# A two-block FFN kernel: reordering VectorE's work in u's pairs, one block fetch per pair, and another order for the last group and its layer norm

**Profiler page.** One profiled execution on the slowest core, in us unless ns is written; L12 is line 12 of the kernel. 1 busy time (PEld: TensorE's weight loads), 2 busy tenths in 40 slices (PEclk: granted clock), 3 DMA queues, 4 the chain that ended last, 5 costly groups with the idle time before them and its releaser, 6 DMA issues.

```text
span 2564.6 us, 33542 instructions; the slowest of 8 cores (2548.8 to 2564.6 us)
## 1 busy us (share of the span) xinstructions
PE 2465.6 (96%) x12042; PEld 1122.5 (44%) x12280; DVE 1286.7 (50%) x1570; ACT 581.0 (23%) x903; POOL 253.3 (10%) x440
## 2 busy tenths in 40 slices
PE   7999999899999999999999998999999999999995
PEld 2444444344444444444444433444444444444442
DVE  2565556674343344433438776653343453433377
ACT  3333433431111111111111244311111111111111
POOL 2000002200000000000000122100000000000000
PEclk9999999999999999999999999999999999999998
DMA  9563556735545565455474677435545745445662
GB/s 156 89 93 58 98 132 95 103 58 107 100 86 106 101 145 107 87 102 106 86 165 83 148 114 105 70 81 106 104 85 107 155 91 107 88 102 107 135 124 74
DMA packets 126416, 267.35 MB, mean 104 GB/s; under 512 B 9392, under 2 KB 66864, under 8 KB 125744
## 3 DMA queue, kind: packets, MB, share of 16 engines
q0 software_dynamic: 87104, 205.55, 47.3%
q1 hardware_dynamic: 39152, 59.64, 7.3%
HBM read 442.36 MB, written 28.31 MB: 184 GB/s over the span
## 4 chain that ended last, share of the span: by engine, by line
PE 88%; DMA 4%; DVE 4%; issue 3%; ACT 1%; POOL 0%; DVEq 0%; ACTq 0%; POOLq 0%
PE PS L802 61%; PE PS L761 9%; PE PS L829 5%; PE PS L645 5%; PE PS L609 3%; DMA PB<-w 2%; PE PS L626 2%; PE PS L723 1%; DMA R<-wT 1%; DMA PB<-w3p 1%; PE PS L617 1%; DVE R L1270 1%; DVE R L905 0%; PE PS L689 0%; PE PS L655 0%
## 5 line engine op out<-in xcount | busy, mean ns | idle before, releaser
L802 PE MATMUL PS<-R,PB 128*128 128x512 bf16 x5248 | 1159.4, 379 | 7.2 <-DVE TMPA L1068 1.4
L802 PEld LDWEIGHTS PS<-R,PB 128*128 128x128 bf16 x5360 | 524.4, 98 | 634.0 <-issue 1.8
L1075 DVE TENSOR_TENSOR TMPA<-TMPA,PS 128x512 f32<-128x512 f32 x66 | 45.4, 688 | 376.7 <-PE PS L802 376.7
L802 PE MATMUL PS<-X1T,PB 128*128 128x512 bf16 x956 | 215.0, 379 | 1.1
L802 PE MATMUL PS<-R 128*128 128x512 bf16 x867 | 194.1, 379 | 0.7
L1417 ACT ACTIVATE R<-TMPA,CFS 128x512 bf16<-128x512 f32 x118 | 85.2, 722 | 374.2 <-DVE TMPA L1075 222.4
L1068 DVE TENSOR_TENSOR TMPA<-PS,TMPA 128x512 f32<-128x512 f32 x66 | 45.6, 691 | 243.7 <-PE PS L802 243.7
L802 PEld LDWEIGHTS PS<-X1T,PB 128*128 128x128 bf16 x976 | 95.5, 98 | 115.2
L802 PEld LDWEIGHTS PS<-R 128*128 128x128 bf16 x880 | 86.1, 98 | 103.8
L1440 ACT COPY MB<-PS 128x512 f32<-128x512 f32 x66 | 38.6, 585 | 395.2 <-PE PS L802 395.2
L1098 DVE TENSOR_TENSOR PS<-MB,PS 128x512 f32<-128x512 f32 x66 | 45.9, 696 | 162.0 <-PE PS L802 162.0
(11 more groups left out here) (192 smaller groups left out, 2640.6 us busy)
## 6 DMA issues: line engine op xcount, KB each, us to landing
PB<-h2p POOLq DMA_DIRECT2D x96, 512.0 KB, 10.0
PB<-h1p POOLq DMA_DIRECT2D x92, 512.0 KB, 9.9
PB<-w POOLq DMA_DIRECT2D x92, 256.0 KB, 5.5
R<-h1p POOLq DMA_DIRECT2D x36, 512.0 KB, 9.0
R<-h2p POOLq DMA_DIRECT2D x32, 512.0 KB, 8.8
spd<-R SPq DMA_DIRECT2D x58, 256.0 KB, 2.0
PB<-w3p POOLq DMA_DIRECT2D x24, 512.0 KB, 11.4
R<-spd SPq DMA_DIRECT2D x6, 1920.0 KB, 23.6
```

The source lines that it names most:

```text
L802: mm = t.matmul(bank, unit(u, c * 128, 128), opnd(kind, tb, o, c), start=(c == 0 and k < 3), stop=(c == 15), skip_group_check=True)
```

**Timings so far.**

| what | value |
|---|---|
| time, median | 2564.84 us |
| the profiled execution's own time | 2566.26 us |
| its span, slowest core | 2564.6 us (cores 2548.8 to 2564.6) |
| TensorE busy (matmuls) | 2465.6 us, 96% |
| VectorE busy | 1286.7 us, 50% |
| ScalarE busy | 581.0 us, 23% |
| GpSimd busy (it issues the weight fetches) | 253.3 us, 10% |
| chain that ended last, by engine | TensorE 88%, DMA 4%, VectorE 4%, issue 3%, ScalarE 1% |

**Reference program.**

```python
h = silu(tlin(x, w1_w, w1_s)) * tlin(x, w2_w, w2_s)          # "u", 4096 wide
h = gelu(tlin(h, h1_w, h1_s), approximate=False)             # 4096 x 4096
h = gelu(tlin(h, h2_w, h2_s), approximate=False)             # 4096 x 4096
return tlin(h, w3_w, w3_s)                                   # back to 1024
...
def tlin(x, w, s): return einsum('bsi,oi->bso', x, w) * s    # w is ternary
...
x = layernorm(x + attention(x))      # gated linear attention with state, 16 heads
x = layernorm(x + ffn(x))            # layernorm: (x - mean) / sqrt(var + 1e-5)
```

**Modification.**

- In each pair VectorE makes the two C22 additions ahead of the next pair's weight sums instead of behind them, and the first product of parts (`u_out` "21") comes behind the C11 additions.
- h1's first four blocks are fetched one behind each of the pairs 12 to 15, not all four ahead of pair 12.
- The last group of token block 1 has its products in another order and its rows in another order; the sum for the mean of rows n = 6 comes between its last two products; squares go to more buffers.
- The last layer norm subtracts the mean first and then multiplies with 1/sqrt(var + eps), where before it multiplied first and subtracted mean times that factor; the rows of n = 6 are centred while the last product and the sums for n = 7 are under way.

```diff
--- before.py
+++ after.py
@@ -366,6 +366,10 @@
         ACC = (VR[:], RS[:])
         ACCQ = (unit_f(11, 0), unit_f(11, 1))
         SQ = TP[:].bitcast(F32)
+        PBf = PB[:].bitcast(F32)
+        SQS = (SQ, PBf[:, 1024:1536], PBf[:, 1536:2048], SQ)
+
+        LAST_ROWS = ((6, 7), (6, 3), (7, 3), (7, 7))
         EB, CB, MC = TMPA[:, 0:512], TMPA[:, 512:1024], MB[:]
 
         rows = Ra[:, 0:57344].rearrange("p (i q) -> p i q", q=3584)
@@ -567,13 +571,13 @@
                             g.wait_ge(v_kw, NCH)
                         else:
                             g.wait_ge(v_nrm, 48)
-                        for role in ("A11", "A12", "A21", "A22"):
-                            load_block(tb, 0, role)
                     if i < WFROM[tb]:
                         panel(tb * 32 + 2 * i)
                         panel(tb * 32 + 2 * i + 1)
                     else:
                         pair_blocks(tb, i)
+                        if i >= 12:
+                            load_block(tb, 0, ("A11", "A12", "A21", "A22")[i - 12])
                 g.wait_ge(p_w, made(tb, 15, 3, 1))
                 for role in ("A11", "A12", "A21"):
                     load_block(tb, 1, role)
@@ -626,7 +630,7 @@
                         mm = t.matmul(bank, w2(c, oc * 128, 128), yw(w, c), start=(c == 0), stop=(c == 7))
                 elif kind in ("lm", "lq") and tl[1] >= 4:
                     n = tl[1]
-                    t.wait_ge(v_ac if kind == "lm" else v_q, 14 * ((n - 4) // 2) + 13 + n % 2)
+                    t.wait_ge(v_ac if kind == "lm" else v_q, 26 if n == 6 else 14 * ((n - 4) // 2) + 13 + n % 2)
                     mm = t.matmul(bank, ONESF, (ACC if kind == "lm" else ACCQ)[n % 2], start=True, stop=True)
                 elif kind in ("lm", "lq"):
                     n = tl[1]
@@ -829,6 +833,38 @@
                         mm = t.matmul(bank, unit(u, c * 128, 128), opnd(kind, tb, o, c), start=(c == 0 and k < 4),
                                       stop=(c == 15), skip_group_check=True)
                     mm.then_inc(p_pr, 1)
+
+            def last_products():
+
+                tb, g = 1, NG - 1
+                kind, m = GROUPS[g]
+                n = seven(tb, g)
+                Y, W, X = banks(g)
+                banks_free(tb, g)
+                for k, (bank, role, o) in enumerate(((Y, "S5", B22), (W, "S2", B11), (Y, "A22", T4), (X, "S1", T1),
+                                                     (Y, "A12", T7), (W, "A11", T3), (W, "A21", T6))):
+                    if role in ("S5", "S2", "S1"):
+                        t.wait_ge(v_s, 5 * n + {"S5": 1, "S2": 2, "S1": 3}[role])
+                    elif role == "A22":
+                        t.wait_ge(s_c, 2 * n + 1)
+                        t.wait_ge(d_a["A22"][g % 2], 16 * (18 * tb + g // 2 + 1))
+                    elif role == "A12":
+                        t.wait_ge(v_c, 5 * n + 2)
+                        t.wait_ge(v_s, 5 * n + 4)
+                    elif role == "A11":
+                        t.wait_ge(v_c, 5 * n + 1)
+                        t.wait_ge(d_a["A11"][g % 2], 16 * (18 * tb + g // 2 + 1))
+                    else:
+                        dense(AT[("lm", 6)])
+                        t.wait_ge(v_c, 5 * n + 4)
+                        t.wait_ge(v_s, 5 * n + 5)
+                    u = unit_of(tb, g, role)
+                    for c in range(16):
+                        mm = t.matmul(bank, unit(u, c * 128, 128), opnd(kind, tb, o, c),
+                                      start=(c == 0 and role[0] == "S"), stop=(c == 15), skip_group_check=True)
+                    mm.then_inc(p_pr, 1)
+                for tile in (("lq", 6), ("lm", 7), ("lq", 7)):
+                    dense(AT[tile])
 
             def group(tb, g):
                 if g in PLAIN:
@@ -881,10 +917,9 @@
                 dense(d)
             for i in range(WFROM[1], 16):
                 pair(1, i)
-            for g in range(NG):
+            for g in range(NG - 1):
                 group(1, g)
-            for d in range(ENDS[1], NT):
-                dense(d)
+            last_products()
 
         @block.vector
         def _(v):
@@ -1108,6 +1143,77 @@
                     plain_out(tb, g)
                 else:
                     combos(tb, g)
+
+            def last_row(j, row, src, first):
+
+                n, oc = row
+                o = ((n % 2) * 2 + (oc >= 4)) * 512
+                if j == 0:
+                    v.wait_ge(d_res, 16 * 8)
+                v.scalar_tensor_tensor(r2(n, oc), src, cf("s3", oc, 1), unit(10, o, 512), ALU.mult, ALU.add
+                                       ).then_inc(v_r, 1)
+                v.wait_ge(v_r, 16 + 12 + j + 1)
+                v.wait_ge(v_ac, 14 + first)
+                v.tensor_tensor(ACC[n % 2], ACC[n % 2], r2(n, oc), ALU.add).then_inc(v_ac, 1)
+
+            def last_square(j, n, first):
+                v.wait_ge(s_q, 16 + 12 + j + 1)
+                v.wait_ge(v_q, 14 + first)
+                v.tensor_tensor(ACCQ[n % 2], ACCQ[n % 2], SQS[j], ALU.add).then_inc(v_q, 1)
+
+            def centre(n, a, b):
+                v.wait_ge(*evac(AT[("lm", n)]))
+                v.wait_ge(s_q, 32 if n == 7 else 30)
+                for oc in range(a, b):
+                    v.tensor_sub(ln_row(n, oc), ln_row(n, oc), mean_of(n)).then_inc(v_ap, 1)
+
+            def scale_rows(n):
+                v.wait_ge(s_rs, n + 1)
+                for oc in range(8):
+                    v.wait_ge(v_ap, 8 * n + oc + 1)
+                    v.tensor_mul(ln_row(n, oc), ln_row(n, oc), rstd_of(n)).then_inc(v_nrm, 1)
+
+            def last_out():
+                tb, g = 1, NG - 1
+                kind, m = GROUPS[g]
+                k7 = 5 * seven(tb, g)
+                Y, W, X = banks(g)
+                differences(tb, g)
+                squares(tb, m - 1, 3)
+                v.wait_ge(p_pr, prod(tb, g, 2))
+                v.wait_ge(s_c, 2 * seven(tb, g) + 1)
+                v.tensor_tensor(EB, W, EB, ALU.add).then_inc(v_c, 1)
+                v.wait_ge(p_pr, prod(tb, g, 3))
+                v.wait_ge(v_c, k7 + 1)
+                v.tensor_tensor(CB, EB, Y, ALU.subtract).then_inc(v_c, 1)
+                v.wait_ge(v_c, k7 + 2)
+                last_row(0, LAST_ROWS[0], CB, 10 - 1)
+                last_square(0, 6, 10 - 1)
+                v.wait_ge(p_pr, prod(tb, g, 5))
+                v.wait_ge(s_c, 2 * seven(tb, g) + 2)
+                v.tensor_tensor(Y, MC, Y, ALU.subtract).then_inc(v_c, 1)
+                v.wait_ge(v_c, k7 + 3)
+                last_row(1, LAST_ROWS[1], Y, 11)
+                v.wait_ge(p_pr, prod(tb, g, 6))
+                v.tensor_tensor(EB, EB, W, ALU.subtract).then_inc(v_c, 1)
+                last_square(1, 6, 11)
+                v.wait_ge(v_c, k7 + 4)
+                last_row(2, LAST_ROWS[2], EB, 10)
+                dense_out(AT[("lm", 6)])
+                last_square(2, 7, 10)
+                centre(6, 0, 3)
+                v.wait_ge(p_pr, prod(tb, g, 7))
+                v.tensor_tensor(W, MC, W, ALU.subtract).then_inc(v_c, 1)
+                dense_out(AT[("lq", 6)])
+                v.wait_ge(v_c, k7 + 5)
+                last_row(3, LAST_ROWS[3], W, 13)
+                centre(6, 3, 8)
+                last_square(3, 7, 13)
+                dense_out(AT[("lm", 7)])
+                dense_out(AT[("lq", 7)])
+                scale_rows(6)
+                centre(7, 0, 8)
+                scale_rows(7)
 
             def mean_rstd(n):
                 v.wait_ge(s_rs, n + 1)
@@ -1292,13 +1398,13 @@
                     apply(row[0], row[1], row[1] + 1)
                 combine(tb, i, "21", 0)
                 combine(tb, i, "21", 1)
+                combine(tb, i, "22", 0)
+                combine(tb, i, "22", 1)
                 if i < 15:
                     weight_sums(tb, i + 1)
-                combine(tb, i, "22", 0)
-                combine(tb, i, "22", 1)
-                u_out(tb, i, "21")
                 combine(tb, i, "11", 0)
                 combine(tb, i, "11", 1)
+                u_out(tb, i, "21")
                 u_out(tb, i, "22")
                 u_out(tb, i, "11")
                 if i == 15:
@@ -1328,14 +1434,9 @@
             for g in range(NG):
                 group_out(0, g)
             u_stage(1, ENDS[0], ENDS[1], [(n, oc) for n in (4, 5) for oc in range(8)])
-            for g in range(NG):
+            for g in range(NG - 1):
                 group_out(1, g)
-            for d in range(ENDS[1], NT):
-                dense_out(d)
-            for n in (6, 7):
-                mean_rstd(n)
-                apply(n, 0, 4)
-                apply(n, 4, 8)
+            last_out()
 
         @block.scalar
         def _(s):
@@ -1438,6 +1539,26 @@
                 if g == 1:
                     s.wait_ge(v_nrm, (32, 48)[tb])
                 s.copy(MC, X).then_inc(s_c, 1)
+
+            def last_out():
+                tb, g = 1, NG - 1
```

(22 more changed lines are left out.)

**Estimate beforehand.** TensorE was taken to set the end nearly everywhere, VectorE to limit the tail. From 2564.8 us, 26 (pairs) and 2.5 (tail) were taken off, giving 2536.3, rounded up to 2538 us for small waits; range 2530 to 2553.

**Effect.** The kernel now needs 1.5% less time.

The changed kernel took 2529.2 and 2529.3 us where the kernel before takes 2561.1 to 2566.2 us: the ratio is 0.985, with a 95% interval of 0.981 to 0.990. (Executions in which one die ran at a lower clock are left out of all comparisons; they occur with either kernel.) The time lies 0.7 to 0.8 us under the lower end of the predicted range of 2530 to 2553 us.

What follows compares the result with a forecast made beforehand.

Steps and rivals of the forecast that it cites:

- the bank of product 3 was held by additions that stood behind the weight sums: u's pairs: product 3 (operands X1T and R) waits for C22 additions queued behind three weight sums, some 1.8 us.
- the next pair's product 7 would not take over the wait: u's pairs: with additions first, the sums end some 3 us behind product 5, ahead of the next pair's product 7.
- 26 of the 27.6 us of waits would come back from the pairs: u's pairs: TensorE waits 27.6 us, 21 times, for VectorE's additions; 26 us of it expected back.
- fetching h1's first blocks one per pair: u's pairs: fetches, one per pair, should only help pair 12's weights land in time; no saving of its own counted.
- the last group and the layer norm would save 2.5 us: Tail, 33.1 us, limited by VectorE: centring n = 6 earlier takes about 4.9 us away; with losses, 2.5 us saved.
- the wait could merely move, for 2595 us: u's pairs: product 7 waits in all 23 pairs for later weight sums, about 2595 us; slower by over 2%, chance 0.02.

**Why the direction was right and the time below the range.**

The kernel became 1.5% faster, as forecast in direction; the terms of the sum made 28.5 us, rounded down to some 27 (2538 us), and about 36 us came: 2529.2 and 2529.3 us against a range whose lower end was 2530 us.

The main cause: in u's pairs TensorE no longer waits in front of product 3, because VectorE makes the C22 additions before weight sums that can wait for weights. With this order alone the kernel took 2536.0 and 2538.3 us against 2561.1 to 2566.2 us before, and the two stages of pairs (one in each token block) shrank by 26.3 us on the slowest core, where the whole change takes 33.1 us out of them. Four long waits with the slow products behind them made some 24 of the 33.1 us, the short waits of the ordinary pairs some 9 (estimates from the waits and the matmul times of the kernel before).

- That the bank of product 3 was held by additions that stood behind the weight sums: right. With the order alone, waits of TensorE for these additions fell from 27.6 to 1.0 us, while 8.7 us of other waits came up.
- That the next pair's product 7 would not take over the wait: right for all pairs but one: in the second pair of token block 1 the changed kernel's product 7 waits 1.8 us.
- That 26 of the 27.6 us of waits would come back from the pairs: this term was mis-sized, it measured 33.1 us, and here the prediction failed. The row of waits was taken as the price of the waits. The row fell by 22.7 us (27.6 to 4.9). Four long waits (4.2 to 6.7 us) were each followed by a product 3 at half the clock, 3.04 to 3.57 us where an ordinary one takes 1.89: 6.1 us in all, and about 2 us more in the products behind them. And a short wait that the profile shows as 0.33 us made the pair 0.49 us longer (12.58 against 12.09 us), since a matmul is shown with 0.379 us where the next one can start after 0.216: 0.16 us more for each of the 16 waits that went (21 less the 5 that are left), 2.6 us. 22.7 + 8.1 + 2.6 = 33.4 us, against 33.1 measured. The slow matmuls stood in a row that the prediction used: a mean of 428 ns for product 3 where the other products had 379. That the order alone brought 26.3 us, close to the 26 forecast, is chance: with it the waits in the pairs fell by only 17.9 us (27.6 to 9.7), and the slow products that went with them (some 6.5 us) and 0.16 us for each of 12 waits made the rest.
- That fetching h1's first blocks one per pair should only help pair 12's weights to land in time, with no term in the sum: the mechanism was right, the missing term was a second error. Alone this fetch took 13.7 us out of the stages (the kernel took 2551.0 to 2552.3 us), because pair 11 of each block lost its long wait; on top of the order it still took out 7.7 us (34.0 less 26.3) on the slowest cores and 5.1 us on the average of all eight, because with the order alone late weights held up pair 12: on the slowest core they stopped its product 1 for 3.1 us, again with the lower clock behind it.
- That the last group and the layer norm would save 2.5 us: right. With both changes to the pairs and the last group as before the kernel took 2531.3 to 2532.7 us, so they bring 2 to 3.5 us. The tail behind the last product is 4.1 us shorter (33.1 to 29.0), and the sum for n = 6 between the last two products gives 1.2 us of it back (the last product starts at 2494.99, the sum ahead of it at 2493.77). Which of its parts brought how much was not tried.
- That the wait could merely move, for 2595 us: it did not. VectorE has the time for the sums: in the changed kernel it still idles 2.4 us ahead of the first addition of an ordinary pair:

```profile
435.01 0.69 DVE L1376 TENSOR_TENSOR R<-PS,R 128x512 f32<-128x512 f32 x1 [2.37 <-PE PS L765]
```

**What to carry to other kernels.**

A row of waits can show less than the waits cost (here the row fell by 22.7 us and the pairs by 33.1): look at how long the same instructions take just behind a long wait and at the granted clock there, and compare whole periods of the loop, with and without the wait. In an in-order queue, put work whose inputs are ready and which frees a buffer ahead of work that may wait for a transfer; and don't let a burst of early fetches stand in front of a fetch that is due soon. When two changes cure the same wait, measure each alone and both together, for here their gains did not add up (26.3 and 13.7 us alone, 34.0 us together).

**What the runs showed of the hardware.**

- Behind long waits the granted clock was low for a stretch in which TensorE was busy without a gap (before, 0.50 from 490.60 to 494.00 us behind a wait of 5.8 us; with the order alone, 0.53 from 480.87 to 484.00 us behind one of 3.1 us), so that the wait of 5.8 us cost another 2.4 us (3.57 less 1.89 us, and 0.7 us in the next product). Behind waits of 0.3 to 1.8 us in the pairs, eight matmuls took 1.89 us as ever. The length of a wait alone does not decide it: in the first pair of the kernel before, eight matmuls took 1.89 us behind a wait of 2.39 us on core 0 and 3.46 us behind one of 2.39 us on core 5, and behind a wait of 3.09 us in pair 11 of token block 1 on core 5 they took 1.89 us.
- Start to start a matmul of 512 columns took 0.42 us behind a long wait (eight from 490.59 to 493.96) and 0.216 us otherwise (eight from 496.43 to 498.16). The Trainium skill, "TensorE: Matmul & The Clock Gate", section "Wait — 56ns, not 53.3ns?", gives 426.7 and 215.7 ns for 512 columns at the two levels; the trace agrees.
- Two cores of one execution with the same program and the same work differ: before, the eight spans lie between 2548.8 and 2564.6 us, and the waits in the pairs between 22.2 and 28.6 us. After, with most of these waits gone, the spans lie between 2518.6 and 2527.6 us.
